# A Mamba-2 scan on eight cores: the factors that weigh x for the state move from GpSimd to VectorE

**Profile.** How to read it: one execution, slowest core, us unless ns; L and a number is a source line. 1 busy time by engine, 2 the same in 40 slices (tenths; PEclk the granted TensorE clock), 3 DMA queues, 4 the chain that set the end, 5 groups by cost and what they waited for, 6 DMA issues and landing times.

```text
span 1943.0 us, 25422 instructions; the slowest of 8 cores (1932.1 to 1943.0 us)
## 1 busy us (share of the span) xinstructions
PE 1719.0 (88%) x9461; PEld 825.9 (43%) x9540; DVE 879.3 (45%) x970; ACT 640.5 (33%) x835; POOL 421.2 (22%) x247
## 2 busy tenths in 40 slices
PE   1579887999965888888699997999999999999999
PEld 0335554444432444444244443444444444444443
DVE  2689866799824788887133331111111112221111
ACT  1343774666545555565133231110000111111000
POOL 6710573150423334343012220000000000000000
PEclk9989999999976999999899998999999999999999
DMA  9312230222463122222947769028226721211222
GB/s 182 129 64 89 88 131 33 32 35 71 98 184 119 66 79 69 87 78 79 210 108 195 196 210 157 5 40 216 100 106 125 114 33 21 34 17 41 108 109 98
DMA packets 91485, 192.25 MB, mean 99 GB/s; under 512 B 17300, under 2 KB 47124, under 8 KB 90100
## 3 DMA queue, kind: packets, MB, share of 16 engines
q1 hardware_dynamic: 40436, 136.15, 21.1%
q0 software_dynamic: 49264, 54.25, 18.0%
q10 hardware_dynamic: 1664, 0.20, 0.1%
HBM read 185.01 MB, written 50.73 MB: 121 GB/s over the span
## 4 chain that ended last, share of the span: by engine, by line
PE 42%; DMA 7%; POOL 1%; issue 0%; SPq 0%; DVE 0%; ACT 0%; DVEq 0%; POOLq 0%; ACTq 0%
PE P L1496 26%; PE P L1518 16%; DMA s_dram<-F_xp 4%; DMA F_w<-w_u 2%; DMA F_xp<-x_own 1%; POOL F_xp L1374 1%; DMA F_h1g<-h_dram 1%; SPq L1440 0%; DMA hnT_dram<-F_hnT 0%; POOL F_wd L1386 0%; DVE F_hnT L1572 0%; DVE F_h L1589 0%; PE PS L1470 0%; SPq L1433 0%; DVE F_io L1596 0%
## 5 line engine op out<-in xcount | busy, mean ns | idle before, releaser
L1496 PE MATMUL P<-F_x,F_w 128*128 128x512 bf16 (+1 forms) x2944 | 643.9, 381 | 32.8 <-PEq L977 17.9
L1496 PEld LDWEIGHTS P<-F_x,F_w 128*128 128x128 bf16 (+1 forms) x2944 | 288.4, 98 | 381.1 <-issue 43.3
L1589 DVE TENSOR_TENSOR F_h<-F_h,P 128x512 bf16<-128x512 bf16 (+1 forms) x184 | 126.5, 687 | 514.9 <-PE P L1496 471.4
L1550 ACT ACTIVATE F_h<-P 128x512 bf16<-128x512 f32 (+1 forms) x184 | 109.7, 596 | 656.7 <-PE P L1496 656.6
L1518 PE MATMUL P<-F_wd,F_h 128*128 128x512 bf16 x996 | 224.4, 379 | 1.7 <-issue 0.3
L1596 DVE SCALAR_TENSOR_TENSOR F_io<-P,F_io 128x1024 f32<-128x1024 f32 x32 | 39.2, 1225 | 282.9 <-PE P L1518 282.9
L1518 PEld LDWEIGHTS P<-F_wd,F_h 128*128 128x128 bf16 x1024 | 98.9, 98 | 123.8 <-issue 6.8
L1172 DVE TENSOR_TENSOR s_E<-s_E,s_G 128x512 bf16<-128x512 bf16 x128 | 117.5, 932 | 50.3 <-ACT s_E L1272 48.5
L1091 PE MATMUL P<-wout,s_ynT 128*128 128x512 bf16 x496 | 125.4, 381 | 8.1 <-DVE s_xn L1196 7.1
L598 DVE SCALAR_TENSOR_TENSOR acc<-xbc,c_convw,acc 128x1024 bf16<-128x1024 bf16 x108 | 130.6, 1277 | 0.0
L535 PE MATMUL P<-Wx,u_own 128*128 128x512 bf16 x501 | 113.3, 386 | 18.7 <-ACT zst L923 18.1
(11 more groups left out here) (184 smaller groups left out, 1842.7 us busy)
## 6 DMA issues: line engine op xcount, KB each, us to landing
stg<-x_own SPq DMA_DIRECT2D x32, 512.0 KB, 3.7
F_io<-s_dram SPq DMA_DIRECT2D x32, 512.0 KB, 3.5
F_w<-w_g POOLq DMA_DIRECT2D x10, 1024.0 KB, 18.0
F_w<-w_u POOLq DMA_DIRECT2D x10, 1024.0 KB, 24.7
stg<-x_pre SPq DMA_DIRECT2D x16, 512.0 KB, 4.8
Wx<-w_in POOLq DMA_DIRECT2D x8, 1024.0 KB, 16.5
sz_dram<-zst SPq DMA_DIRECT2D x32, 256.0 KB, 3.0
s_xn<-w_out POOLq DMA_DIRECT2D x16, 512.0 KB, 4.5
```

Of the source, the lines that this page charges most:

```text
L1496: mm = e.matmul(pr[0:kw, ts(j, 512)], w[:, o:o + kw], xs, start=(dc == 0), stop=(dc == NDC - 1))
L1550: e.activation(Hh[0:kw, o:o + 512], pairs[u % 3][0:kw, 0:512], AF.Silu, scale=SCL if n == 0 else 1.0).then_inc(f_si, 1)
L1589: e.tensor_tensor(Hh[0:kw, o:o + 512], Hh[0:kw, o:o + 512], pairs[u % 3][0:kw, 512:1024], ALU.mult).then_inc(f_rel, 1)
```

**Old kernel.**

| | before |
|---|---|
| median of 3 runs | 1949.01 us |
| the profiled execution: its time, its span | 1944.65 us, 1943.0 us |
| busy in the span: TensorE, VectorE, ScalarE, GpSimd | 1719.0, 879.3, 640.5, 421.2 us |
| busy in 740 to 780 us (two chunks): TensorE, VectorE, ScalarE, GpSimd | 34.42, 33.38, 23.39, 15.73 us of 40.00 |
| `xw` on GpSimd (L1245), whole scan | 30 products, 1949 ns each |

**Reference program.**

```python
h = rmsnorm(hidden_states, norm_w)
z, xBC, dt = split(einsum("bld,ed->ble", h, in_proj_w))
x, Bm, Cm = split(silu(conv(xBC) + conv_b))       # x: 32 heads of 64
dt = softplus(dt + dt_bias); dA = exp(-dt * exp(A_log))
def step(h, inputs):
    h = h * dA_t[:, :, None, None] + einsum('bh,bn,bhp->bhpn', dt_t, B_t, x_t)
    return h, einsum('bhpn,bn->bhp', h, C_t)
y = scan(step) + D[None, None, :, None] * x
y = rmsnorm(y * silu(z), ssm_norm_w)
out = einsum("ble,de->bld", y, out_proj_w)
...
x = x + residual_mlp(h + out) + int8_mlp(xn)
```

**Patch.** The two products of x with its factors for the state (`xw`) leave GpSimd's list, which keeps the two products of the state. VectorE does them instead, the first half between `h_add(1)` and score 4, the second between score 5 and `tail`. Operands, types and semaphores stay the same.

```diff
+                    def x_weigh(a):
+                        e.wait_ge(s_xe, 2 * (c + 1) + a + 1)
+                        if c >= 0:
+                            e.wait_ge(s_s, 2 * c + a + 1)
+                        e.tensor_tensor(xw[:, ts(a, 1024)], x_tok[(c + 1) % 2][:, ts(a, 1024)],
+                                        per_head(pd, (c + 1) * 64 + 32 + 16 * a),
+                                        ALU.mult).then_inc(s_xw, 1)
...
                     if live and nxt:
                         h_add(1)
+                    if c + 2 < NCH:
+                        x_weigh(0)
                     if nxt:
                         score(4)
                         score(5)
+                    if c + 2 < NCH:
+                        x_weigh(1)
                     if po:
                         tail()
...
                             e.tensor_tensor(Hst[:, ts(a, 1024)], Hst[:, ts(a, 1024)],
                                             per_head(gam, c * NH + 16 * a), ALU.mult).then_inc(s_hg, 1)
-                    if c + 2 < NCH:
-                        for a in range(2):
-                            e.wait_ge(s_xe, 2 * (c + 1) + a + 1)
-                            if c >= 0:
-                                e.wait_ge(s_s, 2 * c + a + 1)
-                            e.tensor_tensor(xw[:, ts(a, 1024)], x_tok[(c + 1) % 2][:, ts(a, 1024)],
-                                            per_head(pd, (c + 1) * 64 + 32 + 16 * a),
-                                            ALU.mult).then_inc(s_xw, 1)
```

**After the run.** Slower: a run takes 1.8% more time than it did.

The changed kernel takes 1983.55 us (median of 4 runs, 1980.39 to 1984.85) against 1948.91 us: a ratio of 1.0179, 95% interval [1.0165, 1.0193], or about 35 us more. The profiled execution took 1984.62 us, its span is 1983.0 us. Some executions of these kernels fall into a slower state, in which the cores of a die show a lower granted clock: a median given here is that of all executions, a ratio that of the executions outside this state alone.

A forecast was written before the change was run, and what follows sets the result against it. It took VectorE's unbroken stretch up to `tail`, which TensorE's projection waits for, to bound each chunk. Adding 1.2 to 1.9 us for each of 14 chunks, 17 to 27 us, gave 1966 to 1976, likeliest 1970 us; range 1947 to 1987.

The forecast's parts named there:

- the way round a chunk: Scan: the path leads through VectorE's stretch without idle time, from the fourth score on; TensorE's output projection waits for `tail`.
- half 1 lies fully on the path: VectorE between score 5 and `tail`: half 1 of x adds another 1.2 us directly on the path.
- half 0 holds up GpSimd: Half 0 lies across GpSimd's first state product, delaying it some 0.7 us; scores 4 and 5 end 0 to 0.7 later.
- nothing comes back from GpSimd: Score 3's 1.1 us gain cancels half 0's 1.2; GpSimd's shorter busy time returns nothing, as it idles before x's products.
- the sum: Scan: 1.2 to 1.9 us more for each of 14 chunks, 17 to 27 us, so 1966 to 1976 us.
- the way to a faster end: VectorE takes its products before GpSimd gets in; `tail` starts near 774.1 instead of 774.77, 0.7 us a chunk, 1939 us.

**Why the prediction was right about the way and short on the size.**

**The cause.** The change put the two products of x at two places of VectorE's order that lie on the way round a chunk: with exactly the same products on VectorE, but one moved ahead of score 3 and the other behind the gate of the next chunk, the kernel took 1950.63 us, as before the change (ratio 0.999 to 1951.92 us, its time when run again beside it), instead of 1983.55. The loss of about 35 us has two parts of unlike kind. Twelve intervals between tails (`tail` is the step of VectorE that TensorE's next projection waits for) grew by 33.40 us on the slowest core; with eight idle matmuls put into TensorE's wait, which keep its clock up, 18.45 of these are left, and they are waiting. The other 14.95 are a TensorE clock that falls behind the longer wait.

**Right: half 1 lies fully on the path.** The prediction put half 1 of x, at 1.2 us by the nearest form of instruction (1215 ns), between score 5 and the tail that TensorE's projection waits for. It takes 1.21 us there, and with half 1 alone moved to the next chunk the interval between two tails fell from 21.82 to 20.68 us, by 1.14.

**Right, but smaller: half 0 holds up GpSimd.** The prediction said that VectorE's product, with both inputs in SBUF, would lie across the start of GpSimd's first state product and push it, and with it scores 4 and 5, up to 0.7 us back. GpSimd's pair took 4.38 us instead of 3.94, and scores 4 and 5 ended 0.27 us behind it. With half 0 alone moved away the pair is back at 3.94 us and the interval 0.44 us shorter. So a VectorE product with two inputs in SBUF and a product of GpSimd hold each other up here, in whichever order they come. The Trainium skill says so too: its page "SBUF — State Buffer", section "Who interferes with whom", has a VectorE instruction with two SBUF inputs contend with a GpSimd instruction that reads SBUF, and says that the order of issue decides which of the two is blocked. The trace before the change agrees: beside GpSimd's product of x the addition to the state, with one input in PSUM, keeps its 1.21 us, while the score behind it grows from 0.43 to 0.98 us and ends 0.28 us after GpSimd's product (767.12 against 766.84):

```profile
764.82 2.02 POOL L1245 TENSOR_TENSOR s_xw<-s_x,s_pd 128x1024 bf16<-128x1024 bf16 x1 [10.49 <-PE P L1077]
...
764.99 1.21 DVE L1180 TENSOR_TENSOR Hst<-Hst,P 128x1024 f32<-128x1024 f32 x1
766.14 0.98 DVE L1172 TENSOR_TENSOR s_E<-s_E,s_G 128x512 bf16<-128x512 bf16 x1
```

**Right, with one step wrong: nothing comes back from GpSimd.** The prediction let the 1.1 us that score 3 gains pay for half 0. Score 3 did fall from 1.57 to 0.43 us, but the start of GpSimd's pair did not hang on it: the pair waits for ScalarE's cast of the state and starts 5.64 us after the first half of the addition to the state, before the change (764.99 to 770.63) and after it (758.76 to 764.40). With half 0 moved away, VectorE idles 1.00 us ahead of score 4. So half 0 cost next to nothing by its length, and 0.44 us by holding up GpSimd.

**Wrong: the sum left the clock out.** It priced a chunk at 1.2 to 1.9 us, 17 to 27 us in all, so 1966 to 1976 us with 1970 as the likeliest; the waiting it priced is 1.58 us a chunk, inside that, and 14 chunks of it come to 22 us. The 1983.55 us lie outside that sum. They lie inside the stated range, 1947 to 1987, but by its margin: no step of the prediction gives a time above 1976. What failed is the unspoken step that TensorE would only wait, and then go on at the pace it had. Its wait for the tail grew from about 0.5 to 2.06 us, and behind such a wait the granted clock fell to its lower level in most chunks: the eight matmuls that follow took 2.4 to 3.6 us instead of 1.89, and the interval was 23.3 to 24.5 us instead of 21.82, in nine of twelve chunks. With eight idle matmuls put into the wait, the clock stood at 1.00 from 680 to 900 us instead of 0.95, the intervals were 21.8 us throughout, and the kernel took 1973.22 us, 1.0107 times the kernel before run beside it, against 1.0179 without them: with the clock kept up it comes near the forecast of 1970. The term that was missing measures 14.95 us over twelve intervals.

**Wrong: the way to a faster end.** The prediction's case for it was that VectorE would get its products done one after another before GpSimd came in, and the tail with them. Scores 4 and 5 ended 0.27 to 0.29 us behind GpSimd's pair in all 13 chunks of the slowest core that have a tail and a pair, and half 1 only then began.

**What to carry to other kernels.**

An engine's busy share says little of what an added instruction costs; where it stands in the engine's order says it. Look in the timeline for the stretch with no idle time that ends in something another engine waits for, keep new work out of it, and put it where a bracket shows idle time as long as the work: here 1.35 us ahead of score 3 took a product of 1.22 us for nothing. And price a new wait of TensorE twice, once for its length and once for the clock behind it, by reading the length of the matmuls that follow a wait of that size.

**What the runs showed of the hardware.**

How often the clock fell went with the wait ahead of the projection, with TensorE's other work and its other waits in a chunk (0.23, 1.10 and 0.89 us) the same in each kernel: on the slowest core behind 2.06 us, as the change left it, in 9 of 12 chunks; behind 1.62 us, with half 0 moved, in 6 of 12; behind 0.92 us, with half 1 moved, in one of 12; behind 0.5 us, before the change and with both moved, in none. A fall cost about 1.5 us of the interval (23.3 to 23.4 against 21.82 us; 22.8 to 23.0 against 21.38), about as much again as the 1.58 us of waiting that the change added to a chunk. Why a wait of one length lets the clock fall in some chunks and not in others, no run here shows. The Trainium skill, on its page "TensorE: Matmul & The Clock Gate", Part 1, tells of the same two levels, 1.2 GHz for an idle array and 2.4 GHz for a busy one. The trace of the changed kernel has both, a granted clock of 1.00 over the 1.8 us behind one of these waits and a mean of 0.57 over the 3.8 us behind the next; but here the lower level comes to an array that is at work for most of a chunk of 22 us. Filling the wait with matmuls that nobody reads kept the clock up.
